# A state-space loop: two of eight products with C per group move from VectorE to GpSimd, and the folds go

### Which function is being tuned?

```python
def mamba_block(x, ...):                       # called for two layers
    xm, res = jnp.split(x @ in_w.T + in_b, 2, axis=-1)
    xm = silu(causal_conv(xm, conv_w) + conv_b)          # 256 channels
    x_dbl = xm @ xp_w.T
    delta = jax.nn.softplus(x_dbl[..., :64] @ dt_w.T + dt_b)
    Bm, Cm = x_dbl[..., 64:80], x_dbl[..., 80:96]        # 16 states
    A = -jnp.exp(A_log)

    def step(h, ins):
        d_t, B_t, C_t, u_t = ins
        dA = jnp.exp(d_t[:, :, None] * A)
        h = h * dA + (d_t * u_t)[:, :, None] * B_t[:, None, :]
        y = jnp.einsum('bds,bs->bd', h, C_t)
        return (h, y)
    _, ys = jax.lax.scan(step, h0, ...)
    y = (ys + xm * D_ssm) * silu(res)
    return y @ out_w.T + out_b
```

### What was edited?

GpSimd makes no folds; TensorE sums both states of every unit. The pairs c = 1 and c = 4 of each group are scanned by VectorE into an SBUF tile `pool_state` that holds one pair. GpSimd multiplies it by C in place, three pairs behind its pushes, and TensorE sums it in its step c + 3, after the sum of pair c + 2. The other six pairs go as before, through the ring of two pairs. The semaphore counts follow, and a value tile of the cross attention is laid out without its last gaps (77x1024 f32 in place of 77x1280), so that ScalarE's copy into it has another access pattern. The hunks left out change those counts, that tile, and where the tails call the folds.

```diff
@@ -2074,7 +2072,9 @@
 
     PUSHES, SLOTS, PARTS, GATES = 8, 2, 4, 3
     RING = 3
-    FOLDED, FOLD_BEHIND = tuple(range(0, UNITS, 2)), 6
+    POOL_PAIRS, SUM_BEHIND, POOL_BEHIND = (1,4), 2, 3
+    SHARED = len(POOL_PAIRS)
+    OWN = PAIRS - SHARED
     BC_PARTS = 4
 
     LAYERS, G = 2, 2
...
@@ -2110,7 +2110,7 @@
     bc_rows = sb("bc_rows", [2 * DS, N])
     bc_dram = nc.dram_tensor("bc_dram", (2, 2 * DS, N), F32, kind="Internal").ap()
     part = sb("part", [128, PARTS, CH, N])
-    folded_part = sb("folded_part", [128, 2, N])
+    pool_state = sb("pool_state", [128, 2, CH, N])
     y = sb("y", [128, 2, N])
 
     decay_ps = [s.ps(f"decay_ps{i}", [128, CH, N]) for i in range(2)]
...
@@ -2179,7 +2179,10 @@
 
         return (later["x1"] if v >= NG else x), G * (v % NG)
 
-    folds = lambda g, u: len(FOLDED) * g + sum(1 for f in FOLDED if f <= u)
+    own = lambda g, c: OWN * g + c - sum(1 for p in POOL_PAIRS if p < c)
+    shared = lambda g, c: SHARED * g + POOL_PAIRS.index(c)
+    part_of = lambda g, u: 2 * (own(g, u // 2) % (PARTS // 2)) + u % 2
+    sums = lambda g, u: 2 * own(g, u // 2) + u % 2 + 1
 
     def decay_at(n):
 
...
@@ -2290,15 +2294,19 @@
                 nc.tensor.matmul(y_ps[:].rearrange("p h t -> p (h t)"), zero_row[:, 0:128], zero_row[:], start=True, stop=False)
             if u < 2:
                 nc.tensor.matmul(y_ps[:, h, 0:N], d_diag[:, h, :], u_in[:, g % 2, h, :], start=False, stop=False)
-            if u in FOLDED:
-                pe.wait_ge(part_folded, folds(g, u))
-                last = nc.tensor.matmul(y_ps[:, h, 0:N], const["ident"][:], folded_part[:, (folds(g, u) - 1) % 2, :], start=False, stop=False)
-            else:
-                pe.wait_ge(weighted, n // 2 + 1)
+            pe.wait_ge(weighted, own(g, u // 2) + 1)
+            for i in range(CH):
+                last = nc.tensor.matmul(y_ps[:, h, 0:N], const["ident"][:], part[:, part_of(g, u), i, :], start=False,
+                                        stop=u == UNITS - 1 and i == CH - 1)
+            last.then_inc(summed, 1)
+
+        def sum_pool_states(g, c):
+
+            pe.wait_ge(pool_weighted, shared(g, c) + 1)
+            for h in range(2):
                 for i in range(CH):
-                    last = nc.tensor.matmul(y_ps[:, h, 0:N], const["ident"][:], part[:, u % PARTS, i, :], start=False,
-                                            stop=u == UNITS - 1 and i == CH - 1)
-            last.then_inc(summed, 1)
+                    last = nc.tensor.matmul(y_ps[:, h, 0:N], const["ident"][:], pool_state[:, h, i, :], start=False, stop=False)
+            last.then_inc(pool_summed, 1)
 
         def project_out(g):
 
...
@@ -2351,13 +2359,16 @@
             for c in range(PAIRS):
                 for u in range(2 * c - 2, 2 * c):
                     if c >= 1:
-                        sum_states(g, slot, u)
+                        if c - 1 not in POOL_PAIRS:
+                            sum_states(g, slot, u)
                     elif out >= 0:
                         sum_states(out, 1 - slot, UNITS + u)
                     if u % 2 == 0:
                         if out >= NG and c == 6:
                             memory_read(out)
                         guest(2 * (PAIRS * g + c))
+                if c - 1 - SUM_BEHIND in POOL_PAIRS:
+                    sum_pool_states(g, c - 1 - SUM_BEHIND)
                 if more and c == 1:
                     project_bc(g + 1, 1 - slot)
                 if more and c == 2:
...
@@ -2657,24 +2668,29 @@
             n = UNITS * g + u
             dve.wait_ge(decayed, n + 1)
             dve.wait_ge(pushed, n // 2 + 1)
-            after(dve, weighted, (n - SLOTS) // 2 + 1)
+            if u // 2 in POOL_PAIRS:
+                after(dve, pool_summed, shared(g, u // 2))
+                dst = pool_state[:, u % 2]
+            else:
+                after(dve, weighted, own(g, u // 2))
+                dst = state_ps[:, u % SLOTS]
             flat = lambda a: a.rearrange("p i t -> p (i t)")
-            nc.vector.tensor_tensor_scan(flat(state_ps[:, n % SLOTS]), flat(decay_at(n)), flat(push_all[:, n % PUSHES]), 0.0, ALU.mult, ALU.add).then_inc(scanned, 1)
+            nc.vector.tensor_tensor_scan(flat(dst), flat(decay_at(n)), flat(push_all[:, n % PUSHES]), 0.0, ALU.mult, ALU.add).then_inc(scanned, 1)
 
         def weigh(g, c):
 
             n = UNITS * g + 2 * c
             dve.wait_ge(scanned, n + 2)
-            if c % (PAIRS // BC_PARTS) == 0:
+            if c % (PAIRS // BC_PARTS) == 0 or c - 1 in POOL_PAIRS:
                 dve.wait_ge(c_in[g % 2][c // (PAIRS // BC_PARTS)], 16 * (g // 2) + 16)
-            after(dve, summed, n + 2 - PARTS)
-            first = n % PARTS
+            after(dve, summed, 2 * own(g, c) + 2 - PARTS)
+            first = part_of(g, 2 * c)
             rows = c_rows(g % 2)[:, CH * c:CH * c + CH].unsqueeze(1).to_broadcast([128, 2, CH, N])
             nc.vector.tensor_tensor(part[:, first:first + 2], state_ps[:], rows, ALU.mult).then_inc(weighted, 1)
 
         def gate_y(g, slot):
 
-            dve.wait_ge(summed, UNITS * g + UNITS)
+            dve.wait_ge(summed, sums(g, UNITS - 1))
             dve.wait_ge(gates_ok, g + 1)
             after(dve, out_done, g)
             after(dve, outT_done, g - NG)
...
@@ -2722,7 +2738,8 @@
                 if g > 0 or c > 0:
                     scan(g, 2 * c)
                     scan(g, 2 * c + 1)
-                weigh(g, c)
+                if c not in POOL_PAIRS:
+                    weigh(g, c)
                 if out >= NG + 1 and c == 1:
                     norm(out - 1)
                 if out >= NG and c == 7:
...
@@ -2815,23 +2832,18 @@
             nc.gpsimd.tensor_tensor(push_all[:, first:first + 2], rows, drive[:, slot].unsqueeze(2).to_broadcast([128, 2, CH, N]),
                                     ALU.mult).then_inc(pushed, 1)
 
-        def fold(g, u):
-
-            if u not in FOLDED:
-                return
-            k = folds(g, u) - 1
-            pool.wait_ge(weighted, (UNITS * g + u) // 2 + 1)
-            if k >= 2:
-                gk, uk = (k - 2) // len(FOLDED), FOLDED[(k - 2) % len(FOLDED)]
-                pool.wait_ge(summed, UNITS * gk + uk + 1)
-            nc.gpsimd.tensor_tensor(folded_part[:, k % 2, :], part[:, u % PARTS, 0, :], part[:, u % PARTS, 1, :], ALU.add).then_inc(part_folded, 1)
-
-        def push_and_fold(g, slot, c):
+        def weigh(g, c):
+
+            pool.wait_ge(scanned, UNITS * g + 2 * c + 2)
+            pool.wait_ge(c_in[g % 2][c // (PAIRS // BC_PARTS)], 16 * (g // 2) + 16)
+            rows = c_rows(g % 2)[:, CH * c:CH * c + CH].unsqueeze(1).to_broadcast([128, 2, CH, N])
+            nc.gpsimd.tensor_tensor(pool_state[:], pool_state[:], rows, ALU.mult).then_inc(pool_weighted, 1)
+
+        def push_and_weigh(g, slot, c):
 
             push(g, slot, c)
-            behind = UNITS * g + 2 * c - FOLD_BEHIND
-            if behind >= 0:
-                fold(behind // UNITS, behind % UNITS)
+            if c - POOL_BEHIND in POOL_PAIRS:
+                weigh(g, c - POOL_BEHIND)
 
         def add_x(g):
 
```

More of the change, by code:

```diff
@@ L771, in cross_attention @@
     KEYS = G * KV
-    BODIES, PAIRS = 8, 8
+    BODIES, PAIRS, OWN, SHARED = 8, 8, 6, 2
     s = Scope(nc, stack, "xa", phases)
@@ L775, in cross_attention @@
     normed_x, weighted, scanned = (end.sems[n] for n in ("normed", "weighted", "scanned"))
-    gated, remembered, activated = (end.sems[n] for n in ("gated", "remembered", "activated"))
+    gated, remembered, activated, pool_weighted = (end.sems[n] for n in ("gated", "remembered", "activated", "pool_weighted"))
     def sb(name, shape, dtype=F32):
@@ L802, in cross_attention @@
     cT = sb("cT", [128, 2, G, KV])
-    v = sb("v", [KV, 2, G, 4, HG * (Q + HD)])
+    v = sb("v", [KV, 2, G, 4, HG * Q])
     scales, biases = sb("scales", [128, 2]), sb("biases", [128, 4, HG])
@@ L904, in score_pair @@
                 pe.wait_ge(scanned, 2 * PAIRS * BODIES)
-                pe.wait_ge(weighted, PAIRS * BODIES)
+                pe.wait_ge(weighted, OWN * BODIES)
             if n == UNITS:
@@ L991, in evict @@
                 if g == 0:
-                    act.wait_ge(weighted, PAIRS * (BODIES - 1))
+                    act.wait_ge(weighted, OWN * (BODIES - 1))
+                    act.wait_ge(pool_weighted, SHARED * (BODIES - 1))
                 ins = nc.scalar.copy(xT[:, g, :], side[:])
@@ L995, in evict @@
                 act.wait_ge(zeros_ok, 2 * g + 2)
-                ins = nc.scalar.copy(v[:, g].rearrange("p b j (h e) -> p b (j h) e", h=HG)[:, :, :, 0:HD],
-                                     side[0:KV, :].rearrange("p (b h e) -> p b h e", b=G, h=H))
+                whole = v[:, g]
+                blocks = bass.AP(tensor=whole.tensor, offset=whole.offset, ap=[whole.ap[0], [HG * Q, 4 * G], [Q + HD, HG], [1, HD]])
+                ins = nc.scalar.copy(blocks, side[0:KV, :].rearrange("p (n h e) -> p n h e", h=HG, e=HD))
             else:
```

(20 more changed lines are left out.)

### What did one profiled run look like?

The page is one execution under the profiler, slowest core; times in us unless marked ns, Lnnn a source line. Parts: engine busy times, 40 slices in busy tenths (PEclk is TensorE's granted clock), DMA queues, the critical chain, the costliest instruction groups (busy, mean ns, idle before and its releaser), DMA issues. The chain is left out here.

```text
span 680.4 us, 12068 instructions; the slowest of 8 cores (676.6 to 680.4 us)
## 1 busy us (share of the span) xinstructions
PE 541.5 (80%) x4017; PEld 353.0 (52%) x4017; DVE 544.4 (80%) x977; ACT 408.8 (60%) x985; POOL 388.7 (57%) x354
## 2 busy tenths in 40 slices
PE   2799987669798858786968787868787899869894
PEld 1355655326365635454646464635465556535563
DVE  1666887896675689999999999999997548767886
ACT  1576834136454775867676768667674578346562
POOL 3547145533243288878787999876993243124442
PEclk9889996779899979899798888979898789979998
DMA  7830001000000355972818080707100000000000
GB/s 155 254 58 2 2 3 32 1 0 1 2 1 1 92 160 136 274 192 82 197 72 223 28 231 20 247 1 192 57 1 1 2 1 2 3 1 1 1 17 16
DMA packets 20240, 47.02 MB, mean 69 GB/s; under 512 B 6579, under 2 KB 9476, under 8 KB 19410
## 3 DMA queue, kind: packets, MB, share of 16 engines
q1 hardware_dynamic: 20178, 46.25, 25.1%
HBM read 45.46 MB, written 0.79 MB: 68 GB/s over the span
## 5 line engine op out<-in xcount | busy, mean ns | idle before, releaser
L2815 POOL TENSOR_TENSOR ss_push<-ss_b_all,ss_drive 128x1024 f32<-128x1024 f32 x64 | 150.6, 2354 | 9.6 <-DVE ss_drive L2194 9.0
L2662 DVE TENSOR_TENSOR_SCAN ss_state_ps<-ss_decay_ps,ss_push 128x512 f32<-128x512 f32 x128 | 149.9, 1217 | 5.4
L2512 ACT ACTIVATE ss_decay_ps<-ss_delta,ss_neg_a 128x254 f32<-128x254 f32 x256 | 109.5, 467 | 48.2 <-DVE ss_state_ps L2662 44.1
L2673 DVE TENSOR_TENSOR ss_part<-ss_state_ps,ss_c_all 128x1024 f32<-128x1024 f32 x64 | 78.4, 1225 | 6.8 <-PE ss_y_ps L2299 4.7
L2299 PE MATMUL ss_y_ps<-ss_part,w_first_ident 128*128 128x256 f32 x256 | 74.7, 420 | 0.0
L2295 PE MATMUL ss_y_ps<-ss_folded_part,w_first_ident 128*128 128x256 f32 x128 | 44.9, 435 | 36.8 <-POOL ss_folded_part L2827 36.8
L2827 POOL TENSOR_TENSOR ss_folded_part<-ss_part 128x256 f32<-128x256 f32 x64 | 46.8, 732 | 25.0 <-DVE ss_part L2673 24.8
L2299 PEld LDWEIGHTS ss_y_ps<-ss_part,w_first_ident 128*128 128x128 f32 x256 | 54.4, 214 | 11.3 <-issue 2.5
L2027 POOL TENSOR_TENSOR em_hid_low<-em_hid,em_hid_high 128x512 f16<-128x512 f32 x24 | 27.8, 1161 | 49.6 <-ACT em_hid_high L1779 49.4
L2027 POOL TENSOR_TENSOR gm_hid_low<-gm_hid,gm_hid_high 128x512 f16<-128x512 f32 x24 | 27.8, 1160 | 43.3 <-ACT gm_hid_high L1779 42.8
L2295 PEld LDWEIGHTS ss_y_ps<-ss_folded_part,w_first_ident 128*128 128x128 f32 x128 | 21.9, 202 | 51.4 <-POOL ss_folded_part L2827 47.7
(11 more groups left out here) (441 smaller groups left out, 1527.9 us busy)
## 6 DMA issues: line engine op xcount, KB each, us to landing
ss_b_all<-bc_dram SPq DMA_DIRECT2D x32, 512.0 KB, 10.5
ss_c_all<-bc_dram SPq DMA_DIRECT2D x32, 512.0 KB, 11.6
w_moe_d_gate<-d_gate SPq DMA_DIRECT2D x1, 1024.0 KB, 10.7
w_moe_d_up<-d_up SPq DMA_DIRECT2D x1, 1024.0 KB, 13.5
w_moe_d_down<-d_down SPq DMA_DIRECT2D x1, 1024.0 KB, 14.2
w_moe_e_gate<-e_gate SPq DMA_DIRECT2D x1, 1024.0 KB, 19.4
w_moe_e_up<-e_up SPq DMA_DIRECT2D x1, 1024.0 KB, 21.3
w_moe_e_down<-e_down SPq DMA_DIRECT2D x1, 1024.0 KB, 23.2
```

The source lines that it names most:

```text
L2512: last = nc.scalar.activation(seq(decay_at(n)[:, i, :]), seq(delta[:, slot, h, :]), ACT.Exp, scale=neg_a[:, h, CH * c + i:CH * c + i + 1])
L2662: nc.vector.tensor_tensor_scan(flat(state_ps[:, n % SLOTS]), flat(decay_at(n)), flat(push_all[:, n % PUSHES]), 0.0, ALU.mult, ALU.add).the ...
L2673: nc.vector.tensor_tensor(part[:, first:first + 2], state_ps[:], rows, ALU.mult).then_inc(weighted, 1)
L2815: nc.gpsimd.tensor_tensor(push_all[:, first:first + 2], rows, drive[:, slot].unsqueeze(2).to_broadcast([128, 2, CH, N]), ALU.mult).then_in ...
```

### What were the times without the change?

| | us |
|---|---|
| median of three runs (lowest, highest) | 684.34 (681.16, 691.28) |
| the profiled execution's own time | 682.23 |
| its span, slowest core | 680.4 |
| VectorE busy | 544.4 (80%) |
| TensorE matmuls busy | 541.5 (80%) |
| ScalarE busy | 408.8 (60%) |
| GpSimd busy | 388.7 (57%) |

### What happened to the run time?

Change in run time: +5.5%.

| | before | after |
|---|---|---|
| median, us | 685.46 (681.16 to 691.28) | 721.39 (718.15 to 723.07) |
| profiled execution's own time, us | 682.23 | 722.6 |
| its span, slowest core, us | 680.4 | 720.8 |
| loop, first scan's start to last scan's end, slowest core, us | 274.9 | 315.3 |
| VectorE busy in the loop, us | 261.73 | 252.03 |

The ratio is 1.055, with an interval of 1.050 to 1.060: the change costs about 36 us, where 19 to 20 us, and so 703 us (690 to 714), was predicted. In the profiled executions the loop grew by 40.4 us and the span by 40.4 us, so the whole difference lies between the first scan and the last (the part ahead of it grew by 1.4 us and the part behind it shrank by as much).

What follows compares the result with a forecast made beforehand. The prediction took VectorE to bound the state-space loop, busy 28.85 of 30 us in one stretch. Stalls of about 46 us less savings of 26 us gave plus 19 or 20 us, so 703 us, range 690 to 714.

Steps and rivals of the forecast that it cites:

- a wait for a buffer: State-space loop: the fifth pair's scan waits for TensorE's sum of the second pair, stopping VectorE in each of eight groups.
- The stall: VectorE's stop before the fifth pair's scan: near 6 us in seven groups, 3.7 us in the first, about 46 us.
- the coincidence at the start of the stall: When the fourth product ends, TensorE has only just finished the output projection and begins the third pair's sum.
- The price of the sums: TensorE's sums ahead of the fifth pair's scan: about 1.8 us each, three of them 5.4 us.
- The first group: The loop's first group has no projection before it and stalls about 3.7 us.
- about even: GpSimd's work per group: eight folds fewer and two products more roughly cancel.
- The savings: VectorE in the loop: 16 products of 1.23 us, 21.6 us with issue gaps, plus waits; 26 us in all.
- waits for the ring: VectorE's waits for TensorE's sums, 4.7 us in all, of which perhaps most would go.
- The way out that the prediction named: TensorE has caught up when the fourth product ends; 3.7 us stall against 3.3 saved, about 687 us; within 2%: 0.31.
- TensorE's extra sums bind the loop: Rival set for the follow-up without folds: VectorE waits for the ring, time over 700 us; no chance given.

### Why the prediction had the right sign and too small a size

**The main cause, foreseen.** The kernel became about 36 us slower, and the main cause is a wait for a buffer. The change took two of eight products with C per group off VectorE and gave them to GpSimd, through an SBUF tile that holds one pair. VectorE's scan of the fifth pair waits until TensorE has summed the second, and TensorE does this behind the third and fourth pairs' sums. The trace after shows VectorE idle for 55.2 us there, in eight stalls of 4.8 to 8.4 us, inside a loop (first scan to last) that grew by 40.4 us. With only another place given to the fifth pair's states the idle time was 0.0 us and the loop took 268.9 us in place of 315.3. With the sum one step earlier in TensorE's order and no less work, 22.1 us of the idle time went. This mechanism is shown.

**The stall was sized too small.** The prediction reckoned six us for each of seven groups and 3.7 us for the first, 46 us in all; measured were 48.6 us in the seven and 6.6 us in the first, 55.2 us. The eight stalls, in order (us):

| scan began | stall | projection ended after the fourth product | third and fourth pairs' sums, start to end |
|---|---|---|---|
| 266.15 | 6.60 | no projection | 6.00 |
| 302.48 | 5.13 | -0.18 | 3.62 |
| 342.24 | 8.19 | 2.88 | 3.62 |
| 380.55 | 6.74 | 1.42 | 3.62 |
| 420.48 | 8.38 | 1.60 | 5.13 |
| 459.84 | 7.80 | 2.48 | 3.62 |
| 503.53 | 7.58 | 0.88 | 5.00 |
| 546.24 | 4.77 | -3.50 | 6.57, with a wait for the product |

The step that failed in the seven groups is the coincidence at the start of the stall. The prediction took TensorE to end its output projection just as the fourth product ends, as in the one group of the old trace that it had read, where the two were 0.14 us apart. But the projection does not follow VectorE's scans. In the stall at 420.48 us, from the end of the product with the gate to the end of the projection TensorE and ScalarE took 11.07 us (402.63 to 413.70), and in the same group before 11.13 us (382.21 to 393.34), while VectorE, with one product fewer, came to the end of its fourth pair in 9.47 us and not in 10.99. So it stood there 1.60 us early instead of 0.14. Over the first six of the seven groups the projection ended 9.1 us in sum behind the product.

The price of the sums was about right: 3.6 us was reckoned for two, and four stalls have 3.62 us. Two have more. In the one at 420.48 us TensorE was granted the lower of its two levels of clock for the first 3 us, as these rows of it show (granted clock 0.50, then 1.00); in the one at 503.53 us ten matmul instructions of the cross attention lay between them. The first group, priced at 3.7 us because it has no projection, stalled 6.6 us: the granted clock was 0.50 from 256.2 to 262.9 us, and its first two sums took 6.00 us.

```profile
413.50:416.50 3.00, 3.00 (x9) 2.37 (x9) 0.00 (x0) 2.69 (x6) 3.00 (x3) 0.50 0.96 162
416.60:420.40 3.80, 3.80 (x20) 3.24 (x18) 0.00 (x0) 0.00 (x0) 0.36 (x1) 1.00 0.92 151
```

With 55.2 us in place of 46 and nothing else changed, the prediction's own sum would have come to about 712 us (an estimate), still within its range of 690 to 714. The next cost, which the sum lacked, carries it beyond.

**A cost that was missed: GpSimd's product beside VectorE's softplus.** The prediction called GpSimd's work about even, eight folds fewer against two products more per group, and put what its new instructions do to VectorE at nothing. GpSimd's own time was indeed no more (234.9 us busy in the loop before, 227.9 after). But the fifth pair's product starts just when VectorE begins the softplus series, and one of the series' first two operations, 0.67 to 0.69 us each by themselves, took 2.72 or 2.74 us in every one of seven groups. The two took 24.0 us there, 13.2 us before; with only that product moved behind the next group's deltas they took 9.6 us. So 10.8 us of the increase over before came from here. The normalisation's four operations in the loop grew by 2.4 us too (3.1 to 5.6). With all products on VectorE they took 2.3 us, but with only the fifth pair's product moved still 5.2, so which product delays them is not shown; one pair of them, 2.61 us long, ended at 488.70 us, just behind a GpSimd product that ran from 486.25 to 488.62. The Trainium skill ("SBUF — State Buffer", section "SBUF: two separate sides") says that VectorE and GpSimd share one pair of SBUF ports, and that when a VectorE operation with two SBUF inputs meets a GpSimd operation that reads SBUF, whichever starts second is blocked for the whole of the first. The trace agrees: GpSimd's product ran from 422.90 to 425.25, and VectorE's operation, begun at 423.05, ended at 425.79, 0.54 us after it.

**The savings were sized right, as far as they went.** Sixteen products of 1.23 us went from VectorE (19.7 us), and so did 4.7 us of waits for the ring, as foreseen. The account of the loop then closes roughly: -19.7 - 4.7 + 55.2 + 10.8 + 2.4 is 44.0 us, less about 2 us for the issue gaps of sixteen products, against 40.4 us measured; small operations of the statistics, which vary between executions, are left out.

**The rivals.** The way out that the prediction named, that TensorE would have caught up by the end of the fourth product, did not happen in six of the seven groups that have a projection, or in the first: it was further behind. Only before the last stall had it ended its projection ahead of the product. That TensorE's extra sums bind the loop is refuted, since with all products on VectorE and no folds the loop took 268.2 to 269.1 us, 6 us less than before. What the change could have brought shows with both costs taken away, a second place for the fifth pair's states and its product behind the deltas: a loop of 261.8 us, 13 us shorter than before, and a ratio of 0.986 (0.974 to 0.999) to the kernel before. With only the second pair on GpSimd the idle time before the scans into SBUF was 0.0 us too, but the loop took about 270 us on six of eight cores, as VectorE then waited 11.8 us for TensorE at the ring of its own products. With only the contention left in (the second place for the states, the product still beside the softplus), VectorE was busy for 255.87 us, hardly less than the 257.05 us with no product moved at all: there the contention gave back nearly all that the move had saved.

**Still open.** Whether the changed loop shifts the granted clock in the blocks before and after it was not tried. With the second place for the states, cores of one execution differed by 16.4 us in the time after the last scan, and with all products on VectorE by 23.6 us. Moving the fifth pair's product behind the deltas also took 7 us of the idle time away, and the reason is open.

### What carries over to other kernels?

When work moves to a helper engine through a buffer of its own, ask who frees that buffer, and count everything that stands ahead of the freeing instruction in that engine's queue; a buffer for one item used twice in a group put 55 us of idle time into this loop, and the same sum one step earlier, with no work less, took 22 us of it back. Look also at what the busiest engine does while the helper's new instruction runs: here a VectorE operation of 0.68 us lasted 2.74 us, until GpSimd's had ended. When you carry over a coincidence from the old trace ("the projection ends as the product ends"), follow both chains back to where they part, since speeding up one of them moves it against the other, and look at it in every group: in the old trace the projection ended 0.14 us after the product in the group that was read, and up to 1.30 us after it in others.

### What did the runs show of the hardware?

- VectorE operations that read two SBUF tiles (128x512 f32) took 0.67 to 0.69 us alone and up to 2.74 us with a GpSimd product of 2.35 us beside them. With the second place for the states one of them took 4.0 to 5.0 us on every core, 4.98 us on the slowest: it began at 400.93 while a push ran (400.69 to 403.05), the pair's product followed that on GpSimd at once (403.01 to 405.36), and VectorE's operation ended only at 405.91, after both. The scans, with one input in PSUM and one in SBUF, took 1.19 to 1.23 us all the same beside GpSimd's pushes.

```profile
400.93 4.98 DVE L2663 SCALAR_TENSOR_TENSOR ss_conv<-ss_conv,ss_drive 128x512 f32<-128x512 f32 x1 [0.19 <-ACT ss_conv L2518]
```

- Sixteen fp32 instructions of 256 columns took 3.62 us at a granted clock of 1.00, and 5.13 us where the first 3 us had a granted clock of 0.50; the eight behind them, at 1.00, took 1.89 us.
- In one execution of one program, the part behind the last scan took 162.4 us on core 0 and 175.9 us on core 1. Over the same 35 us TensorE's granted clock was 1.00 on core 0 and 0.54 on core 1, though there it was busy for 33.5 of them.
